# A VectorE wait for GpSimd's subtraction, and another order of SyncE's transfers, in a graph attention kernel

### What is the reference?

```python
w_m = (efeat @ W_msg + b_msg).reshape(E, in_f, -1)
w_a = (efeat @ W_attn + b_attn).reshape(E, in_f, -1)
h_src = feat[src][:, :, None]
e1 = w_m * h_src
e2 = w_a * h_src
seg_max = jax.ops.segment_max(e2, dst, num_segments=N)
ex = jnp.exp(e2 - seg_max[dst])
denom = jax.ops.segment_sum(ex, dst, num_segments=N)
attn = ex / denom[dst]
ft = jax.ops.segment_sum(e1 * attn, dst, num_segments=N)
return ft.sum(axis=1)
...
x = _layernorm(x + gnn(...), axis=-1)
```

### What does the change do?

VectorE's weighing of half 0 of tile t gets one more wait: `rest2` of prep tile t+6 has to be done. It holds for tiles 0 to 91. In SyncE's order within an iteration, the load of flags goes ahead of the store of a prep tile, and the load of a new prep tile's features and source indices goes from the first place to behind the store of the maxima.

```diff
--- before.py
+++ after.py
@@ -551,19 +551,19 @@
             load_flags(0)
             for t in range(FIRST, LAST + 1):
                 q = t + LEAD
-                if q + 2 > PREP_RING:
-                    load_prep(q + 2)
                 if t + 4 > 1:
                     load_records(t + 4)
                 if t == -2:
                     sp.wait_ge(masks_ready, 1)
                     sp.dma_start(tab_d[:, 0:3 * WIDE], c_tab[:, 0:3 * WIDE]).then_inc(masks_stored, 16)
                 load_mask(t + 2)
+                if t + 3 > 0:
+                    load_flags(t + 3)
                 if q - 2 > 1:
                     store_prep(q - 2)
-                if t + 3 > 0:
-                    load_flags(t + 3)
                 store_maxima(t)
+                if q + 2 > PREP_RING:
+                    load_prep(q + 2)
                 if t == TILES:
                     for u in range(2):
                         sp.wait_ge(recmax_stored[u], 16 * (TILES // 2))
@@ -1356,6 +1356,8 @@
             def weigh(t, half):
                 if not tile(t):
                     return
+                if half == 0 and t + 6 < PREPS:
+                    v_eng.wait_ge(in_rest2, t + 7)
                 v_eng.wait_ge(exp_done, t + 1)
                 m = em[:, t % RING, 4 * half:4 * half + 4, :, 1, :]
                 V.tensor_tensor(m, m, em[:, t % RING, 4 * half:4 * half + 4, :, 0, :], ALU.mult).then_inc(weighted, 1)
```

### What does the profiler show before the change?

How to read it: one execution, slowest core, us unless ns; L and a number is a source line. 1 busy time by engine, 2 the same in 40 slices (tenths; PEclk the granted TensorE clock), 3 DMA queues, 4 the chain that set the end, 5 groups by cost and what they waited for, 6 DMA issues and landing times. The chain is left out here.

```text
span 1498.3 us, 21574 instructions
## 1 busy us (share of the span) xinstructions
PE 1313.9 (88%) x5815; PEld 684.8 (46%) x5815; DVE 1457.0 (97%) x1380; ACT 1035.4 (69%) x2108; POOL 1049.3 (70%) x1028
## 2 busy tenths in 40 slices
PE   4569999999999999999999999999999999999950
PEld 2334544444444444444444444444444455555430
DVE  8879999999999999999999999999999999999988
ACT  5247777777777777777777777777777777676642
POOL 6788788888888888888888888888888841128011
PEclk9659999999999999999999999999999999999975
DMA  2344555555444444444445444444444432238230
GB/s 56 67 104 118 145 133 146 168 171 160 126 129 127 126 125 125 125 126 126 130 128 126 128 130 132 128 126 126 128 127 126 128 115 89 90 105 216 78 95 11
DMA packets 178941, 182.18 MB, mean 122 GB/s; under 512 B 50222, under 2 KB 133395, under 8 KB 178822
## 3 DMA queue, kind: packets, MB, share of 16 engines
q1 hardware_dynamic: 147622, 163.81, 34.6%
q0 software_dynamic: 31200, 17.00, 10.0%
HBM read 87.18 MB, written 93.39 MB: 121 GB/s over the span
## 5 line engine op out<-in xcount | busy, mean ns | idle before, releaser
L632 POOL DMA_INDIRECT split<-x_parts,edge_src x784 | 807.9, 1030 | 233.9 <-issue 218.6
L1052 PE MATMUL bank_pair<-em,row_onehot 128*128 128x512 f32 x1760 | 850.7, 596 | 0.8 <-ACT sum_rows L859 0.8
L1343 DVE TENSOR_TENSOR em<-bank_prod,h_rows 128x1024 f32<-128x1024 f32 x440 | 513.4, 1205 | 12.0 <-PE bank_prod L1038 9.6
L1052 PEld LDWEIGHTS bank_pair<-em,row_onehot 128*128 128x128 f32 x1760 | 316.1, 190 | 203.3 <-issue 166.1
L1361 DVE TENSOR_TENSOR em<-em 128x1024 f32<-128x1024 f32 x209 | 276.3, 1323 | 2.3 <-ACT em L818 2.3
L1038 PE MATMUL bank_prod<-w_rows,partsT 100*128 100x512 bf16 x880 | 268.9, 387 | 3.8 <-DVE em L1343 3.7
L1386 DVE TENSOR_TENSOR em<-em,bank_max 128x2048 f32<-128x2048 f32 x110 | 250.2, 2275 | 3.7 <-ACT node_max L850 3.6
L818 ACT ACTIVATE em<-em 128x2048 f32<-128x2048 f32 x110 | 210.8, 1916 | 0.9 <-DVE em L1386 0.9
L859 ACT COPY sum_rows<-bank_pair 128x512 f32<-128x512 f32 x220 | 128.7, 585 | 107.5 <-PE bank_pair L1052 107.5
L1038 PEld LDWEIGHTS bank_prod<-w_rows,partsT 100*128 100x128 bf16 x880 | 80.0, 100 | 190.2 <-issue 179.7
L842 ACT COPY chunk_fwd<-bank_max 128x512 f32<-128x512 f32 x110 | 64.5, 586 | 134.2 <-PE bank_max L980 134.2
(11 more groups left out here) (273 smaller groups left out, 1319.7 us busy)
## 6 DMA issues: line engine op xcount, KB each, us to landing
sums<-sum_rows SPq DMA_DIRECT2D x110, 512.0 KB, 3.0
rec<-split_records SPq DMA_DIRECT2D x220, 144.0 KB
split_records<-split SPq DMA_DIRECT2D x97, 288.0 KB, 2.1
mask<-tile_table SPq DMA_DIRECT2D x110, 192.0 KB, 3.3
split<-x_parts,edge_src POOLq DMA_INDIRECT x784
rel<-tile_table SPq DMA_DIRECT2D x110, 64.0 KB, 2.9
spare<-in_features SPq DMA_DIRECT2D x97, 64.0 KB
sums<-zeros SPq DMA_DIRECT2D x20, 256.0 KB
```

The lines of the kernel that those rows point to most:

```text
L632: return nc.gpsimd.indirect_dma_start(out, None, src, bass.IndirectOffsetOnAxis(idx, 0))
L1052: mm = nc.tensor.matmul(sums_bank(t, g)[:, :], row_onehot[:, t % RING, g, :], em[:, t % RING, s * GROUPS + g, :, :, :].rearrange("p i m o ...
L1343: V.tensor_tensor(em[:, v, 2 * j:2 * j + 2, :, :, :].rearrange("p s i m o -> p s i (m o)"), bank_prod[j % 2][:, :, :].rearrange("p s (i x) ...
```

### What were the times without the change?

| what | before |
|---|---|
| time, median of three | 1497.74 us (1497.51 to 1498.99) |
| the profiled execution's own time | 1500.08 us |
| its span in the profile | 1498.3 us |
| VectorE busy | 1457.0 us, 97% |
| TensorE busy | 1313.9 us, 88% |
| GpSimd busy | 1049.3 us, 70% |
| ScalarE busy | 1035.4 us, 69% |
| VectorE busy, 500 to 600 us | 100.00 of 100 us |
| TensorE clock granted, 500 to 600 us | 1.00 |
| most gathers of GpSimd, each | 0.94 us, and 0.30 us idle ahead of it |

### Did it help?

Slower: a run takes 1.8% more time than it did.

| what | before | after |
|---|---|---|
| time, median (4 executions each) | 1498.16 us | 1525.72 us (1525.03 to 1526.77) |
| ratio to before | | 1.0184, 95% interval 1.0167 to 1.0202 |
| profiled execution, its span | 1500.08, 1498.3 us | 1526.77, 1524.9 us |
| VectorE busy, whole span | 1457.0 us | 1426.2 us |
| VectorE busy, 500 to 600 us | 100.00 us | 94.06 us |

In later executions the kernel before itself turned out to have two times: 10 of 19 lay between 1463.28 and 1464.89 us, the other 9 between 1497.21 and 1499.65 us; the figures in the table compare with the second kind, to which all four of its executions there belong.

What follows compares the result with a forecast made beforehand. VectorE was taken to bound the kernel; with the wait, GpSimd's 12.65 us cycle against 12.30 us adds 0.35 us for about 77 tiles, 27 us: 1498 + 27 = 1525 us. Predicted 1524 us, range 1461 to 1537 us.

Steps and rivals of the forecast that it cites:

- What bounds the kernel: VectorE, busy all of the time between 300 and 1200 us: 12.30 us a tile with rest2 inside the block, 11.84 without.
- GpSimd's cycle with the wait: GpSimd's gathers, rest1 and rest2 sum to 12.4 us, estimated 12.65 us with the block held; VectorE waits about 0.8 us a tile.
- The number of tiles: About 77 tiles (15 to 91) pay 0.35 us more each, 27 us.
- SyncE's new order costs nothing: The moved load still lands about a tile ahead of its use; VectorE waited for neither flags nor store; no cost.
- The way to the other side: Early rhythm of 11.84 us holds to the prep stream's end: 0.46 us from 77 tiles, 35 us, 1463 us; faster: 0.33.
- The kernel before as a fixed point: The whole kernel before was taken at 1498 us, to which 27 us were added.

### Why was the prediction right in time, and the step of it that missed?

The main cause: with the wait in place GpSimd's cycle for a prep tile, 12.67 us, paces VectorE, whose own work is 11.84 us. The kernel took 1525.7 us against 1498.2 us. What shows it: VectorE waited 61.6 us for GpSimd's second subtraction, 80 times, where it had waited for none before; and with one of GpSimd's eight gathers taken out the kernel took 1459.4 us, and where both engines stood just as they do in the changed kernel, GpSimd's cycle was 11.43 us and VectorE's next block came after 11.85 us. With SyncE's new order and without the wait, the kernel took 1499.2 us, four times of four.

**What bounds the kernel.** The prediction said that VectorE is busy all of the time, that a tile costs 12.30 us where the subtraction falls inside its block of weighings and maxima, and 11.84 us where it doesn't. That was right: in two profiled executions that keep the subtraction outside, with the wait alone and with VectorE's index work moved behind the prep stream, the blocks stayed 11.84 us apart to the end of the prep stream and the kernel took 1464.2 and 1460.9 us. The subtraction inside the block lengthens the second weighing from 1.21 to 1.44 us and the last maximum from 0.67 to 0.91 us, which is the 0.46 us. The Trainium skill, SBUF — State Buffer, section "Who interferes with whom", says that a VectorE instruction with both inputs in SBUF contends with a GpSimd instruction that reads SBUF. The trace agrees: alone the subtraction takes 0.43 us and the weighing 1.21 us, together 1.40 and 1.44 us.

**GpSimd's cycle with the wait.** The prediction summed a cycle of 12.4 us from a place where the block happened to start near the end of the subtraction, added 0.2 us for two gathers held a little longer, and called it 12.65 us. Measured: 12.67 us, and VectorE's wait 0.74 us a tile against the predicted 0.8. Of the 0.2 us, 0.16 us came true, all in the first gather (1.93 in place of 1.77 us; the second stayed at 1.95 us). Another 0.08 us lay outside the gathers. In the rhythm of 11.84 us the two gathers that meet the block take 1.07 and 1.97 us, 0.84 us less together, and that is the whole difference of 0.83 us a tile: a block held until the subtraction ends starts 0.13 us ahead of the first gather, where it costs 1.93 us, and not 0.96 us ahead of it, where it costs 1.07 us. So the wait itself keeps GpSimd at its slower pace. The same page of the Trainium skill, in the section "A bandwidth-pool intuition that's wrong (but worth ruling out)", describes a GpSimd-issued transfer beside a VectorE `tensor_copy` that lies waiting for its descriptors until VectorE lets go of the port, rather than one that runs slowly. The traces fit a wait and not a slow transfer, here beside other instructions: the longest gathers, of 3.93 to 4.94 us in place of 0.94 us, all ended 4.9 us after the block's start, wherever they had started. What they waited for isn't shown, VectorE ran four instructions in that time, and other gathers got through between two of them.

**The number of tiles.** About 77 were predicted to pay 0.35 us more; 78 steps paid 0.376 us, 29.3 us, less 2.7 us from the start. That the sum came out within 1 us of the 27 us predicted was partly luck: the errors nearly cancelled.

**SyncE's new order costs nothing: this step missed.** The prediction put it at nothing, since VectorE waited for neither flags nor store. VectorE did wait for the flags, through TensorE, while the main stream started up: TensorE 6.76 us for them and VectorE 7.08 us for TensorE in the kernel before, 4.68 and 5.01 us with the new order. With that order alone the main stream starts 4.6 us sooner (tile 0's first weighing at 98.60 in place of 103.22 us) and GpSimd does not (its subtraction for that tile at 101.20 in place of 99.86 us), so GpSimd's lead (from the end of its subtraction to the start of VectorE's block) is gone: 2.9 us before, and the subtraction now starts 2.6 us inside the block. With the order alone the subtraction stood inside the block from tile 0 on and four of four executions took 1499 us; of the unchanged kernel, run in turn with them, five of eight took 1464 us. With the wait alone two of four took 1464 to 1466 us and two 1527 to 1529 us; with both parts all ten lay between 1525 and 1533 us. So the wait sets what the bad rhythm costs (12.67 in place of 12.30 us a tile), and the order seems to make the bad rhythm likelier. (The bad rhythm is the one in which the subtraction falls into the block or the block waits for it, the good one that of 11.84 us.) The counts are small, most of these executions are told apart by their times alone, and that the good rhythm is ruled out with both parts isn't shown: with both parts in, and only VectorE's index work moved from behind tile 9 to behind the prep stream, five of seven took 1458 to 1461 us.

**The way to the other side.** The prediction's opposite case, the early rhythm of 11.84 us to the end and 1463 us, is a real state and was priced nearly rightly (1464.2 us with the wait alone), but the changed kernel never showed it. What throws it out, in the profiled execution of 1526.8 us, is VectorE's short index work behind tile 9: the next block comes 13.25 in place of 11.84 us later, a gather meets it 0.80 us after its start and takes 4.11 us, and GpSimd, only 0.47 us ahead, arrives late. With that index work moved behind the prep stream, two executions of seven took more than 1520 us, in place of ten of ten. With the wait alone, GpSimd was 5.21 us ahead at that block, its gather took 4.94 us, and the good rhythm went on. There is a second way in, at tile 0, seen in the profiles of an execution of 1533.3 us and of one of 1531.6 us with the index work moved. In the four profiles compared, it goes with a TensorE clock that is back at 2.4 GHz earlier (0.99 and 0.94 granted from 110 to 115 us, against 0.63 and 0.77). The cause of that moment stays open.

**The kernel before as a fixed point.** The prediction took 1498 us as the one time of the kernel before. It has two, 1464 and 1498 us (only the second was profiled), and the change is 1.8% slower against the one and 4.4% against the other (1.0439, interval 1.0417 to 1.0462). The forecast that it is slower holds for both.

### What carries over to other kernels?

When two engines run in step without waiting for each other, and slow each other where they overlap, read where the instructions of one stand against those of the other, tile by tile: the mean hides two or three rhythms. A wait that forbids the overlap makes the slower engine's cycle the pace, so compare that cycle, at the place where the wait will hold it, with the work of the waiting engine: here 12.67 against 11.84 us, for an overlap that cost 0.46 us. An earlier start of one stream can take away the lead of the other, so after reordering transfers look at the lead (subtraction's end to block's start), and time such a kernel in many executions before believing one number.

### What did the runs show of the hardware that wasn't expected?

A gather that meets VectorE's block of four instructions with both inputs in SBUF (4.0 us long) takes longer than its 0.94 us, and where no subtraction of GpSimd overlaps the block it mostly ends at one of a few moments. Started 0.96 us after the block's start it took 1.07 us, at 0.12 us 1.93 us, at 2.34 us 1.97 us; but at 0.80 us 4.11 us, at 0.97 us 3.93 us and at 0.31 us 4.59 us, each of the last three ending 4.9 us after the block's start. The first ones end at about 2.04 or 4.31 us (a few others at 3.2 us). These ends lie 0.9 us behind the start of the second instruction of the block (1.13 us), of the fourth (3.41 us; of the third, 2.27 us, for the few) and of the instruction that follows the block (4.01 us). It looks as if a gather gets in between two VectorE instructions, or else only behind the block; that was not tested by itself.

The place of the start doesn't decide which of these it is. Two tiles in a row of the kernel before:

```profile
250.46 1.20 DVE L1361 TENSOR_TENSOR em<-em 128x1024 f32<-128x1024 f32 x1
...
250.75 4.61 POOL L632 DMA_INDIRECT split<-x_parts,edge_src  x1 [0.30 <-issue]
...
262.30 1.23 DVE L1361 TENSOR_TENSOR em<-em 128x1024 f32<-128x1024 f32 x1
```

The gather of the earlier trace rows at 262.59 us took 1.77 us, the one at 250.75 us 4.61 us, and both started 0.29 us into their block. What makes the difference stays open. Met once, it can set the rhythm of the 80 tiles behind it.
